# The second norm's statistics and a small copy on ScalarE, 23 sorted tiles for 22, and first layers first

**Profiler page.** The page is one execution under the profiler, slowest core; times in us unless marked ns, Lnnn a source line. Parts: engine busy times, 40 slices in busy tenths (PEclk is TensorE's granted clock), DMA queues, the critical chain, the costliest instruction groups (busy, mean ns, idle before and its releaser), DMA issues.

```text
span 532.7 us, 9971 instructions
## 1 busy us (share of the span) xinstructions
PE 466.6 (88%) x2750; PEld 386.0 (72%) x2750; DVE 400.7 (75%) x1341; ACT 232.6 (44%) x520; POOL 305.9 (57%) x324
## 2 busy tenths in 40 slices
PE   5668764858988999899999999999998999999985
PEld 3446533636977778788888988889787888888753
DVE  3898978889998999659956475886666555787497
ACT  2334444325435549564475354346365434434100
POOL 3345236825047777771777777775477734770374
PEclk9957755769998999999999999999999999999999
DMA  7987998844665667874788888986688866985243
GB/s 218 348 242 234 290 293 267 310 133 137 206 196 175 214 204 235 276 256 132 242 260 257 251 284 256 278 251 230 201 251 285 260 219 211 273 275 186 86 139 117
DMA packets 103075, 122.20 MB, mean 229 GB/s; under 512 B 14056, under 2 KB 91504, under 8 KB 103024
## 3 DMA queue, kind: packets, MB, share of 16 engines
q1 hardware_dynamic: 90352, 86.94, 51.2%
q0 software_dynamic: 12672, 34.62, 21.2%
HBM read 60.71 MB, written 60.82 MB: 228 GB/s over the span
## 4 chain that ended last, share of the span: by engine, by line
PE 53%; DVE 22%; POOL 8%; issue 7%; DMA 5%; SPq 2%; ACT 1%; DVEq 0%; ACTq 0%
PE ring_ps L1120 8%; PE ring_ps L1121 7%; PE ring_ps L1122 7%; PE prod_ps L1120 7%; PE prod_ps L1121 6%; PE prod_ps L1122 6%; PE turn_ps L1116 6%; POOL met L503 5%; PE att_ps L1200 2%; DMA met<-sorted_out,row_at 2%; POOL sorted_in L485 2%; DVE wanted L822 2%; DMA sorted_out<-blocks 2%; POOL sorted_in L512 2%; PE att_ps L1187 2%
## 5 line engine op out<-in xcount | busy, mean ns | idle before, releaser
L503 POOL DMA_INDIRECT met<-sorted_out,row_at x132 | 127.0, 962 | 83.0 <-issue 73.2
L1120 PE MATMUL prod_ps<-w_hi,block_hi 128*128 x400 | 121.3, 303 | 3.2 <-issue 2.1
L1121 PE MATMUL prod_ps<-w_lo,block_hi 128*128 x400 | 113.0, 282 | 0.0
L1122 PE MATMUL prod_ps<-w_hi,block_lo 128*128 x400 | 112.7, 282 | 0.0
L617 ACT ACTIVATE block_hi<-turn_ps 128x512 fp32r<-128x512 f32 x100 | 59.8, 598 | 85.8 <-PE turn_ps L1116 85.3
L625 ACT ACTIVATE blocks<-prod_ps 128x512 f32<-128x512 f32 x100 | 59.6, 596 | 65.3 <-PE prod_ps L1122 62.9
L485 POOL DMA_INDIRECT sorted_in<-xb,row_at x66 | 64.2, 972 | 39.1 <-issue 39.1
L1120 PEld LDWEIGHTS prod_ps<-w_hi,block_hi 128*128 128x128 f32 x400 | 75.8, 190 | 7.5 <-issue 6.6
L984 DVE TENSOR_TENSOR block_lo<-turn_ps,block_hi 128x512 fp32r<-128x512 f32 x100 | 68.5, 685 | 16.3 <-ACT block_hi L617 16.0
L1121 PEld LDWEIGHTS prod_ps<-w_lo,block_hi 128*128 128x128 f32 x400 | 76.2, 190 | 0.1
L512 POOL DMA_INDIRECT sorted_in<-hid,row_at x66 | 64.6, 979 | 20.0 <-issue 19.8
(11 more groups left out here) (168 smaller groups left out, 810.1 us busy)
## 6 DMA issues: line engine op xcount, KB each, us to landing
blocks<-sorted_in SPq DMA_DIRECT2D x100, 256.0 KB
sorted_out<-blocks SPq DMA_DIRECT2D x100, 256.0 KB
sorted_in<-hid SPq DMA_DIRECT2D x9, 1280.0 KB, 7.5
met<-in_w_t SPq DMA_DIRECT2D x12, 512.0 KB, 4.5
xt<-in_x_turned SPq DMA_DIRECT2D x32, 128.0 KB
out<-xb SPq DMA_DIRECT2D x32, 128.0 KB
met<-sorted_out,row_at POOLq DMA_INDIRECT x132
maskb<-in_mask SPq DMA_DIRECT2D x32, 38.5 KB
```

The costliest lines, as they stand in the source:

```text
L503: nc.gpsimd.indirect_dma_start(out=met[:, n, r, :], out_offset=None, in_=sorted_out[layer, q], in_offset=bass.IndirectOffsetOnAxis(ap=row_ ...
L1120: nc.tensor.matmul(dst, a_hi[:, k, :], w_hi[:, k, cols], start=k == 0, stop=False)
L1121: nc.tensor.matmul(dst, a_hi[:, k, :], w_lo[:, k, cols], start=False, stop=False)
L1122: mm = nc.tensor.matmul(dst, a_lo[:, k, :], w_hi[:, k, cols], start=False, stop=k == KD - 1)
```

**Timings so far.**

| | before |
|---|---|
| median of 3 runs | 536.96 us (536.23 to 537.54) |
| the profiled execution's own time | 534.59 us |
| its span | 532.7 us |
| PE busy | 466.6 us (88%) |
| DVE busy | 400.7 us (75%) |
| ACT busy | 232.6 us (44%) |
| POOL busy | 305.9 us (57%) |
| chain that ended last | PE 53%, DVE 22%, POOL 8%, issue 7%, DMA 5% |

**Computes.**

```python
def mixture(inp, C, W):                  # L = 12 experts of 256 x 256
    return sum(C[:, e:e+1] * (inp @ W[e].T) for e in range(L))

def route(xa, U):                        # softmax over the top 3 of 12, zero elsewhere
    topv, topi = top_k(xa @ U.T, 3)
    return zeros.at[rows, topi].add(softmax(topv))

def ffn(x):
    xa = x @ P_w.T
    C1, C2, C3 = route(xa, U1), route(xa, U2), route(xa, U3)
    h = gelu(mixture(x, C1, W1))
    return mixture(h, C2, W2) + C3 @ b2

x = x + tanh(g_xattn) * attention(layernorm(x), ctx, ctx, mask)   # 77 context rows
x = x + tanh(g_ffn) * ffn(layernorm(x))
```

**Modification.** The second norm's mean came from bn_stats and bn_aggr on DVE. Now x1's accumulator gives the row sum, and ACT scales it to the mean (mn), subtracts (xc) and sums the squares (sq). The copy of the three wanted logits in tk goes to ACT (wt), with two buffers, and tk is cut in two (tm, tk). Sorted groups are of 7, 9 and 7 tiles (102 pairs) and nine tiles are dense; all first layers of the sorted groups come before their second layers. The ring for c3_t grows, and all engines' lists are in a new order. A form of wb on DVE is added that the lists do not use.

```diff
-GROUPS = (("D", 2), ("S", 6), ("D", 2), ("S", 9), ("D", 3), ("S", 7), ("D", 3))
-STAGES = ((0, 1), (0, 3), (1, 1), (0, 5), (1, 3), (1, 5))
+GROUPS = (("D", 2), ("S", 7), ("S", 9), ("D", 2), ("S", 7), ("D", 5))
+STAGES = ((0, 1), (0, 2), (0, 4), (1, 1), (1, 2), (1, 4))
...
+            def mn(t):
+                act.wait_ge(done["x1"], count("x1", t))
+                nc.scalar.activation(mean2[:, t:t + 1], sum2[:, t:t + 1], ACT.Copy, scale=1.0 / D
+                                     ).then_inc(done["mn"], 1)
+
             def xc(t):
 
-                act.wait_ge(done["x1"], count("x1", t))
-                nc.scalar.activation(xb[:, t, :], xb[:, t, :], ACT.Identity, bias=mv2[:, t, 0:1],
+                act.wait_ge(done["mn"], count("mn", t))
+                nc.scalar.activation(xb[:, t, :], xb[:, t, :], ACT.Identity, bias=mean2[:, t:t + 1],
                                      scale=-1.0).then_inc(done["xc"], 1)
+
+            def sq(t):
+
+                act.wait_ge(done["xc"], count("xc", t))
+                if t >= 1:
+                    act.wait_ge(done["sq"], count("sq", t - 1))
+                nc.scalar.activation(squares[:, :], xb[:, t, :], ACT.Square, scale=1.0 / float(D) ** 0.5,
+                                     accum_out=var2[:, t:t + 1]).then_inc(done["sq"], 1)
+
+            def wt(t):
+                act.wait_ge(done["tm"], count("tm", t))
+                if t >= 2:
+                    act.wait_ge(done["tk"], count("tk", t - 2))
+                if t == 0:
+                    act.wait_ge(fills_ready, 5)
+                nc.scalar.activation(wanted[:, t % 2, :, 0:TOPK], top[:, z_at(t), :, 0:TOPK], ACT.Copy
+                                     ).then_inc(done["wt"], 1)
...
-                step(nc.vector.scalar_tensor_tensor(xb[:, t, :], att_ps[:, t % 2, PV:PV + D], inv_sum[:, t:t + 1],
-                                                    xb[:, t, :], ALU.mult, ALU.add))
-                dve.wait_ge(dve_step, made[0])
-                step(nc.vector.bn_stats(stats2[:, :], xb[:, t, :]))
-                dve.wait_ge(dve_step, made[0])
-                nc.vector.bn_aggr(mv2[:, t, :], stats2[:, :]).then_inc(done["x1"], 1)
+                nc.vector.scalar_tensor_tensor(xb[:, t, :], att_ps[:, t % 2, PV:PV + D], inv_sum[:, t:t + 1],
+                                               xb[:, t, :], ALU.mult, ALU.add, accum_out=sum2[:, t:t + 1]
+                                               ).then_inc(done["x1"], 1)
...
-            def tk(t):
+            def tm(t):
                 at = z_at(t)
                 dve.wait_ge(done["zc"], count("zc", t))
                 for r in range(R):
                     mm = nc.vector.max(top[:, at, r, :], z[:, at, r, 0:L])
-                step(mm)
-                dve.wait_ge(dve_step, made[0])
-                if t >= 1:
-                    dve.wait_ge(done["tk"], count("tk", t - 1))
-                step(nc.vector.tensor_copy(wanted[:, :, 0:TOPK], top[:, at, :, 0:TOPK]))
-                dve.wait_ge(dve_step, made[0])
+                mm.then_inc(done["tm"], 1)
+
+            def tk(t):
+                at = z_at(t)
+                dve.wait_ge(done["wt"], count("wt", t))
                 for r in range(R):
-                    mm = nc.vector.match_replace(marked[:, at, r, :], wanted[:, r, :], z[:, at, r, :], PICKED)
+                    mm = nc.vector.match_replace(marked[:, at, r, :], wanted[:, t % 2, r, :], z[:, at, r, :], PICKED)
                 mm.then_inc(done["tk"], 1)
...
```

More of the change, by code:

```diff
@@ L65, in gated_xattn_and_routed_ffn @@
     CLEAR = 5
+    LOW_ON_POOL = 12
+    C3_RING = 8
     XT_RING, IN_RING, OUT_RING, MET_RING, H_RING, W_RING = 3, 3, 2, 3, 3, 2
@@ L175, in gated_xattn_and_routed_ffn @@
         probs_t = sb("probs_t", [SC, P])
-        stats2 = sb("stats2", [P, BN])
-        mv2 = sb("mv2", [P, TILES, 2])
+        sum2 = sb("sum2", [P, TILES])
+        mean2 = sb("mean2", [P, TILES])
+        squares = sb("squares", [P, D], BF16)
         rstd2 = sb("rstd2", [P, TILES])
-        var2 = sb("var2", [P, GT])
+        var2 = sb("var2", [P, TILES])
+        var2e = sb("var2e", [P, GT])
         zx = sb("zx", [P, 2, ROUTES])
@@ L182, in gated_xattn_and_routed_ffn @@
         top = sb("top", [P, 2 * GT, R, 8])
-        wanted = sb("wanted", [P, R, 8])
+        wanted = sb("wanted", [P, 2, R, 8])
         marked = sb("marked", [P, 2 * GT, R, ZW])
@@ L354, in wl @@
                 if c >= W_RING:
-                    sp.wait_ge(done["wb"], count("wb", c - W_RING))
+                    sp.wait_ge(*low_part(c - W_RING))
                 src = (w1_t, w2_t)[c // (L // 2)].rearrange("(k p) n -> p k n", p=P)[:, :, pair_cols(c % (L // 2))]
@@ new lines, in _ @@
+            ld(88), ou(6), sto(84), ou(27), ld(89), ou(7), ld(90), sto(85), ou(8), sto(86), ld(91), sto(87)
+            ld(92), ld(93), sto(88), ou(9), sto(89), ou(10), ld(94), sto(90), ld(95), ou(11), ld(96), sto(91)
+            ou(12), sto(92), ou(13), ld(97), ou(28), sto(93), ld(98), ou(14), sto(94), ld(99), ou(15), sto(95)
+            ld(100), ou(16), sto(96), ou(17), ld(101), sto(97), sto(98), sto(99), sto(100), sto(101), ou(29)
+            ou(20), ou(21), ou(22), ou(23), ou(24), ou(30), ou(25), ou(26), ou(31)
@@ L438, in _ @@
             nc.gpsimd.memset(z[:, :, :, :], LOWEST).then_inc(fills_ready, 1)
-            nc.gpsimd.memset(wanted[:, :, :], LOWEST).then_inc(fills_ready, 1)
+            nc.gpsimd.memset(wanted[:, :, :, :], LOWEST).then_inc(fills_ready, 1)
             nc.gpsimd.memset(ones[:, :], 1.0).then_inc(fills_ready, 1)
@@ L462, in r2 @@
                 tiles, n = slice(FIRST[q], FIRST[q + 1]), SIZE[q]
-                pool.wait_ge(done["x1"], count("x1", FIRST[q + 1] - 1))
+                pool.wait_ge(done["sq"], count("sq", FIRST[q + 1] - 1))
                 if q:
                     pool.wait_ge(done["r2"], count("r2", q - 1))
-                nc.gpsimd.tensor_tensor(var2[:, 0:n], mv2[:, tiles, 1], eps[:, 0:n],
+                nc.gpsimd.tensor_tensor(var2e[:, 0:n], var2[:, tiles], eps[:, 0:n],
                                         ALU.add).then_inc(var2_ready, 1)
                 pool.wait_ge(var2_ready, count("r2", q))
-                nc.gpsimd.tensor_tensor(rstd2[:, tiles], var2[:, 0:n], minus_half[:, 0:n],
+                nc.gpsimd.tensor_tensor(rstd2[:, tiles], var2e[:, 0:n], minus_half[:, 0:n],
                                         ALU.pow).then_inc(done["r2"], 1)
@@ L496, in meet @@
                         pool.wait_ge(block_stored[place], stored_by(place, layer, q))
-                    pool.wait_ge(done["wb"], L)
+                    for c in sorted({L - 1, LOW_ON_POOL - 1} - {-1}):
+                        pool.wait_ge(*low_part(c))
                 if met_at[what, t] >= MET_RING:
@@ new lines, in _ @@
+            X(25), X(26), Y(2), Y(3), Y(4), meet("G", 8), Y(5), Y(6), meet("G", 9), meet("G", 10), meet("G", 11)
+            Y(7), meet("G", 12), Y(8), Y(9), Y(10), Y(11), Y(12), meet("G", 13), meet("G", 14), meet("G", 15)
+            Y(13), Y(14), Y(15), meet("G", 16), r2(5), meet("G", 17), meet("G", 20), Y(16), Y(17), Y(20)
+            meet("G", 21), meet("G", 22), meet("G", 23), Y(21), Y(22), Y(23), meet("G", 24), meet("G", 25)
+            meet("G", 26), Y(24), Y(25), Y(26), meet("F", 2), meet("F", 3), meet("F", 4), meet("F", 5)
@@ L610, in cc @@
                 act.wait_ge(done["ct"], count("ct", q, j))
-                nc.scalar.activation(c3_t[:, q % 2, j, :], misc_ps[:, 0:P], ACT.Copy).then_inc(done["cc"], 1)
+                nc.scalar.activation(c3_t[:, (count("ct", q, j) - 1) % C3_RING, :], misc_ps[:, 0:P], ACT.Copy).then_inc(done["cc"], 1)
             def hi(k):
@@ new lines, in _ @@
+            xc(19), sq(19), wh(11), hi(4), ev(3), ex(20), hi(5), zq(20), wt(19), ev(4), pc(20), ex(21), zq(21)
+            hi(6), ev(5), hi(7), mn(20), xc(20), wt(20), sq(20), ev(6), hi(8), ev(7), ex(22), pc(21), zq(22)
+            cc(2, 0), hi(9), ev(8), hi(10), mn(21), xc(21), wt(21), sq(21), pc(22), ev(9), hi(11), ex(23)
+            zq(23), ev(10), hi(12), mn(22), xc(22), wt(22), sq(22), ev(11), pc(23), hi(13), ex(24), zq(24)
+            ev(12), pc(24), hi(14), mn(23), xc(23), wt(23), sq(23), ev(13), mn(24), hi(15), ex(25), xc(24)
@@ new lines, in _ @@
+            c1(11), hi(42), ev(41), hi(43), ge(10), ev(42), c1(12), hi(44), ev(43), hi(45), ge(11), ev(44)
+            cc(4, 0), hi(46), ge(12), ev(45), hi(47), ev(46), cc(4, 1), hi(48), gd(3), ev(47), hi(49), ev(48)
+            cc(4, 2), hi(50), hh(3), ev(49), c1(13), hi(51), mn(30), xc(30), sq(30), ev(50), ge(13), pc(31)
+            hi(52), c1(14), wt(30), cc(4, 3), ev(51), hi(53), ge(14), mn(31), xc(31), ev(52), c1(15), xh(4)
+            hi(54), sq(31), wt(31), ge(15), ev(53), hi(55), ev(54), hi(56), ev(55), hi(57), ev(56), hi(58)
@@ L776, in bg, with wb @@
                                                b2g[:, :].bitcast(F32), ALU.mult, ALU.add).then_inc(b2g_ready, 1)
+            def wb(c):
```

(87 more changed lines are left out.)

273 lines of the change are left out of this document (95 added, 178 removed), and 3 rows, old and new, of the table DONE.

**Effect.** The edit saved 3.4% of the run time.

The changed kernel takes 517.04 us (median of 4 runs, 515.93 to 518.56) against 536.6 us before: a ratio of 0.9655, 95% interval 0.9591 to 0.9719. It is 3.5% faster.

The account below looks back on a forecast made before the run. VectorE was taken to bound the kernel up to about 220 us, PE later, then a GpSimd gather tail. 537 less 11 (PE) less 12 (VectorE) gave 514 us, 8 times in 10 between 500 and 532.

Parts of the forecast that it names:

- the 31 us, idle time included: VectorE, first part: statistics instructions and copy of wanted logits for 28 tiles, with idle time before them; 12 us counted.
- VectorE sets the pace of the first part, and taking work off it pays: Up to about 220 us VectorE sets the pace; moving statistics and copy to ScalarE saves 12 us of about 31.
- One dense tile less saves 11 us of PE, and so 11 us of time: After about 220 us PE is full; one dense tile less against two pairs more saves 11 us.
- PE's "40.0 of 40 us": PE's busy time in a later stretch, given as the sign that PE is full after about 220 us.
- The strongest way to the other side: VectorE-ScalarE round trip stalls VectorE in each tile and the new order leaves PE empty: about 541 us; slower 0.14.
- Its other half: Holding back all second layers leaves PE empty before GpSimd has scattered and gathered; part of the 541 us case.
- ScalarE has room: ScalarE, busy only 17 us from 60 to 100 us, can take some 1 us more per tile.
- The tail of seven tiles' gathers stays: At the end, a tail of some 33 us in which GpSimd gathers the last sorted group stays.

**Why the prediction was right in its time and wrong in one of its two terms.**

The forecast was 514 us (500 to 532) with 517.0 measured, and faster with a chance of 0.82. It was a sum: 537 us, less 11 us for a dense tile's matmuls that PE no longer does, less 12 us of the 31 us, idle time included, that leave VectorE. The total came near; the parts did not.

The main cause of the 19.6 us is the work taken off VectorE, in lists of steps that let it through. With the statistics and the copy put back on VectorE and all else of the change kept, the kernel takes 532.8 us, 15.8 us more than the changed one; tile mix and new order without these moves are worth 2.3 us. (The remaining 1.5 us lie between the kernel before of that run, 535.1 us, and that of the result, 536.6 us.)

The time comes through GpSimd's row of indirect DMAs, the scatters and gathers of the sorted rows. Attention and routing run ahead faster, so the second sorted group's first scatter starts at 153.8 us before, at 137.1 us with the new tiles and lists alone, and at 126.3 us with the moves too. The last indirect DMA ends at 526.3, 518.8 and 502.8 us, though the latter two kernels have twelve more of them. In the changed kernel that row sets the pace from about 220 to 375 us: twelve small GpSimd instructions (16.5 us) put into it there made the changed kernel 12.8 us slower, while 60 of the 72 matmuls of one dense tile taken out changed nothing (516.3 for 517.0 us).

- **VectorE sets the pace of the first part, and taking work off it pays.** Right with the new lists, and somewhat too small: of the 15.8 us that the moves are worth there, 10.9 are the statistics and 4.9 the copy. The forecast put 12 us.
- **One dense tile less saves 11 us of PE, and so 11 us of time.** This is the step that failed, in its second half. The work did go: PE's busy time, with what it does at a granted clock of 0.5 counted half, falls from 439.6 to 426.7 us, and to 429.6 with the moves undone. But PE time does not come out as time one for one. With 60 of the 72 matmuls of one dense tile left out, 12.4 us of such work in the old kernel, only 3.3 us came through there, and 0.8 us in the changed kernel, within the noise. PE's "40.0 of 40 us" was read as a bound for the whole second part. In that stretch, from 340 to 380 us, GpSimd did wait for stored blocks, for 10.4 us, and with the tile's matmuls left out that hole became 2.1 us shorter, as did one near 235 us. Elsewhere PE was only filling the time that GpSimd's row took: with fewer matmuls it idled and the row went on at its pace (30.2 us busy in 40 for 30.6). Part of what PE saved also went into a lower granted clock: its busy time fell by 9.1 us, not 12.4.
- **What the sorted tile costs elsewhere was left out.** It brings twelve more indirect DMAs, an estimated 15.2 us (twelve times 1.27 us from start to start) of a row of whose time most counts: 12.8 of 16.5 us, in the kernel with twelve more GpSimd instructions. Tile mix and new order together are worth 2.3 us when the moves are undone (ratio 0.9975, interval across 1): the holes between the DMAs are 22.0 us shorter in all and the row starts 2.5 us earlier, twelve more DMAs lengthen it by 15.2, and 4.8 us come back between the last gather and the end. No run has the new tiles without the new order, so that the order alone shortens the holes is likely but not shown.
- **The new order was not in the sum, and in the runs made the moves pay only with it.** Moved to ScalarE within the old tiles and lists, statistics and copy gave 3.8 us in one placement and nothing in another (537.8 us), although VectorE was busy 28.7 us less. The two halves of the change do not add: 2.3 and at most 3.8 us apart, 19.6 us together. Old tiles and stages with all lists made anew for the moves were not tried.
- **The strongest way to the other side, the round trip from VectorE to ScalarE and back,** is real, but not in the lists of the change. In the old lists ScalarE waited 18.8 us for the maxima in the one placement, and VectorE 10.9 us for the copies in the other, between 30 and 180 us. In the changed kernel VectorE waits 0.4 us for them in all. Its other half, that PE stands empty while all second layers are held back, did not come: from 150 us to the end PE is busy for 342 of 364 us.
- **ScalarE has room.** Right: it took 1.0 us more a tile and is busy for 48% of the span.
- **The tail of seven tiles' gathers stays.** Right: they take 27 us, from 475.8 to 502.8 us, and then 11.2 us follow, where there were 6.4.

The Trainium skill, in "Perfetto Trace Analysis", section "Optimizing Scalar/DVE Operations", says that with a saturated VectorE it may make sense to hand some of its work to ScalarE. The runs agree with the new tiles and lists (15.8 us) and hardly with the old ones (3.8 us and nothing), so "may" is the word to read in it.

**What to carry to other kernels.**

An engine that shows 76% may set the pace (GpSimd here), and one that shows 100% may give back little when it is relieved (PE here): take work from one and add needless work to the other before a term is put on either. When one kind of tile is turned into another, price it on every engine, here some 11 us less on PE against 15.2 us more on GpSimd. A move between engines with fixed lists is worth what the lists let through; judge it with lists that put other work into the round trip.

**What the runs showed of the hardware that was not expected.**

A VectorE instruction can be stretched by the GpSimd instruction that it happens to meet. Before the change, the copy of the wanted logits took 171 ns by the median, but four of 32 took 1.5 to 2.4 us; these four lie beside GpSimd's subtraction that makes w_lo, which takes 2.4 us. In the changed kernel the copy is on ScalarE, and two other VectorE instructions met that subtraction. The timeline of VectorE in the changed kernel (start us, duration):

```profile
64.84 4.74 DVE L898 TENSOR_TENSOR work<-upto,blocks_of 128x144 f32<-128x144 f32 x2
```

And that of GpSimd at the same time:

```profile
64.70 4.71 POOL L483 TENSOR_TENSOR w_lo<-met,w_hi 128x1024 fp32r<-128x1024 f32 x2 [1.23 <-ACT w_hi L584]
```

The same instruction took 0.30 us each time before the change (L856, at most 311 ns), and here the two take 2.4 us each and end 0.2 us behind GpSimd's pair. The Trainium skill, in "SBUF — State Buffer", section "SBUF: two separate sides", says that VectorE and GpSimd hold a common pair of ports as a whole for the length of an instruction, and that a VectorE operation with two inputs in SBUF meets a GpSimd one that reads SBUF; the trace agrees, 4.74 us beside 4.71.

PE's granted clock went with how far attention and routing were ahead. With the statistics and the copy back on VectorE it was 0.76 from 100 to 140 us, where PE did 165 matmuls, and in the changed kernel 0.90, with 199. Both are a mixture of 0.5 and 1.0, that is 1.2 and 2.4 GHz. The stretches at 0.5 add up to 93 us in the one and 72 us in the other, of which 82 and 65 us lie ahead of 150 us, where PE idles most. PE did 68 us of its busy time at that level in the one and 56 us in the other; at twice the speed that difference is 5.8 us less, of the 8.6 us between the 463.5 and 454.9 us that the same 2708 instructions of PE take.
